# Expert pairs packed without free places, VectorE products from tile 215, and gathers and row sums on a common pace

**Trace summary.** The page is one execution under the profiler, slowest core; times in us unless marked ns, Lnnn a source line. Parts: engine busy times, 40 slices in busy tenths (PEclk is TensorE's granted clock), DMA queues, the critical chain, the costliest instruction groups (busy, mean ns, idle before and its releaser), DMA issues.

```text
span 965.6 us, 19412 instructions
## 1 busy us (share of the span) xinstructions
PE 797.0 (83%) x6988; PEld 502.4 (52%) x6988; DVE 849.4 (88%) x679; ACT 589.9 (61%) x943; POOL 564.3 (58%) x378
## 2 busy tenths in 40 slices
PE   2967954697674998999898889899889986898998
PEld 2625632253232665666566566666566653454556
DVE  7699699999996998999978888999889989999862
ACT  3572126433353887788767777788678865565751
POOL 5000528775585765665655565676556658877760
PEclk9979986687555999999998998999899977799899
DMA  9659604635546999999999999999999999346443
GB/s 331 231 193 342 223 22 153 218 115 177 153 122 191 266 289 278 300 288 291 259 274 266 283 246 270 280 282 301 276 281 277 289 260 209 97 122 181 115 112 97
DMA packets 178126, 216.29 MB, mean 224 GB/s; under 512 B 50641, under 2 KB 137554, under 8 KB 177810
## 3 DMA queue, kind: packets, MB, share of 16 engines
q1 hardware_dynamic: 168818, 189.88, 70.0%
q0 software_dynamic: 9216, 25.18, 8.3%
HBM read 143.56 MB, written 71.30 MB: 223 GB/s over the span
## 4 chain that ended last, share of the span: by engine, by line
PE 30%; SPq 14%; DVE 10%; POOL 9%; issue 8%; DMA 7%; ACT 5%; POOLq 0%; DVEq 0%
PE ps L1320 12%; DVE H L1182 7%; DMA WE<-w_exp_dram 5%; PE ps L1331 4%; POOL WE L701 4%; PE ps L1390 4%; SPq L466 4%; PE ps L1436 4%; SPq L515 3%; SPq L520 3%; ACT ps L842 3%; DVE U L1159 3%; POOL XG L701 2%; PE ps L1398 2%; PE ps L1452 1%
## 5 line engine op out<-in xcount | busy, mean ns | idle before, releaser
L1182 DVE TENSOR_TENSOR_SCAN H<-ps,U 128x1024 f32<-128x1024 f32 x256 | 581.4, 2283 | 42.6 <-ACT ps L842 38.6
L842 ACT ACTIVATE ps<-ps,Acur 128x1024 f32<-128x1024 f32 x256 | 278.9, 1090 | 168.4 <-PE ps L1331 165.0
L679 POOL TENSOR_TENSOR U<-X,B 128x1024 f32<-128x1024 f32 x98 | 232.8, 2376 | 177.7 <-DMA X<-g_d 121.6
L1320 PE MATMUL ps<-H,CB 128*32 128x128 f32 x4096 | 246.2, 395 | 0.0
L1331 PE MATMUL ps<-PK,sel 24*128 24x512 bf16 x828 | 150.3, 429 | 86.7 <-DVE H L1182 61.6
L1320 PEld LDWEIGHTS ps<-H,CB 128*32 128x32 f32 x4096 | 138.6, 128 | 84.6 <-issue 34.6
L1331 PEld LDWEIGHTS ps<-PK,sel 24*128 24x128 bf16 x828 | 42.5, 92 | 195.7 <-issue 184.6
L665 POOL DMA_INDIRECT xg_d<-XN,slot x96 | 98.6, 1027 | 67.9 <-DVE slot L1139 27.7
L679 POOL TENSOR_TENSOR U<-GS,B 128x1024 f32<-128x1024 f32 x49 | 117.1, 2390 | 16.6 <-DVE H L1182 14.4
L1390 PE MATMUL ps<-XT,WE 128*128 128x128 f32 x640 | 93.0, 292 | 21.8 <-DMA WE<-w_exp_dram 21.7
L1390 PEld LDWEIGHTS ps<-XT,WE 128*128 128x128 f32 x640 | 87.8, 204 | 33.0 <-issue 29.8
(11 more groups left out here) (190 smaller groups left out, 771.8 us busy)
## 6 DMA issues: line engine op xcount, KB each, us to landing
X<-g_d SPq DMA_DIRECT2D x196, 256.0 KB, 6.0
WE<-w_exp_dram SPq DMA_DIRECT2D x160, 256.0 KB, 4.7
xg_d<-CB SPq DMA_DIRECT2D x20, 1024.0 KB, 11.0
XG<-xg_d SPq DMA_DIRECT2D x80, 256.0 KB, 7.0
yg_d<-YO SPq DMA_DIRECT2D x80, 256.0 KB, 6.9
PK<-pk_d SPq DMA_DIRECT2D x64, 128.0 KB, 5.5
pk_d<-H SPq DMA_DIRECT2D x12, 256.0 KB, 3.7
X<-x_dram SPq DMA_DIRECT2D x4, 512.0 KB, 5.5
```

The source lines that it names most:

```text
L679: nc.gpsimd.tensor_tensor(U[:, c % 4, :], rows, B2[:, b * L:(b + 1) * L], ALU.mult).then_inc(u_pool, 1)
L842: nc.scalar.activation(a_tile(c), a_tile(c), ACT.Exp, scale=Acur[:, b, pair:pair + 1]).then_inc(a_ready, 1)
L1182: V.tensor_tensor_scan(H[:, (s // GRP % 2) * GRP + s % GRP, :], a_tile(s), U[:, s % 4, :], 0.0, ALU.mult, ALU.add).then_inc(scan_done, 1)
L1320: ins = mm(o, CB[:, b, 16 * j + i, :], hb[:, :, :, 16 * j + i], start=(i == 0), stop=(i == 15))
```

**Timings so far.**

| | before |
|---|---|
| median of 3 runs | 966.51 us (965.6 to 974.28) |
| profiled execution | 967.35 us, span 965.6 us |
| mean granted TensorE clock | 0.883 |
| DVE busy | 849.4 us (88%) |
| PE busy | 797.0 us (83%) |
| ACT busy | 589.9 us (61%) |
| POOL busy | 564.3 us (58%) |
| HBM | 223 GB/s over the span |

**Computes.**

```python
xn = layernorm(x)
# state space: 256 channels x 64 states, a recurrence over time
dt = softplus(...); B, C = projections of norm(xn)
h[t] = exp(dt[t] * A) * h[t-1] + dt[t] * B[t] * xn[t]
ssm  = (sum_n(h[t] * C[t]) + x * D_param) @ out_proj.T
# experts: shared part, and 6 of 64 routed
shared = relu2(xn @ w_up) @ w_down
routed = sum over 6 experts of route_w * (relu2(xn @ w1[e]) @ w2[e])
out = x + ssm + shared + routed
```

**Patch.** The 80 pairs take all places in a row (REST), so that the last is 12 scans earlier. GpSimd makes products only to tile 214 instead of 226 (LATE). Gathers begin at scan 207 instead of 216, one a scan for four scans, and from scan 211 on are paced at 2.2 for each scan, each batch behind that scan's end; before, all behind the last product came in one row. The sums follow the gathers: what was gathered at a scan is added two scans later, at most to the end of a token tile, instead of three rows in each scan from 225 to 256. The residual is loaded back into XN one token tile each eighth scan from 70 on, instead of one each scan from 208 on.

```diff
--- before.py
+++ after.py
@@ -10,6 +10,7 @@
 
 
 
+import math
 import numpy as np
 import concourse.bass as bass
 from concourse import mybir
@@ -37,15 +38,14 @@
 GRP = 8
 PRE = 1
 NPRE = PRE * SL
-LATE = (BLK - 1) * SL + 3
+LATE = 215
 COMB = 2
-GATHER0 = 216
-EARLY = LATE - 4 - GATHER0
-ROW_AT = [225 + 2 * n for n in range(16)]
+GATHER0 = 207
+PACE = 2.2
 MBUF = 3
 NPAIR = 80
 SLOTS = SL // 2 * (BLK - 1 - PRE)
-REST = 14
+REST = NPAIR + 1
 FIRST = 4
 AHEAD, PER_SCAN = 32, 2
 NMT = 2 * NPAIR
@@ -61,7 +61,7 @@
 PARTS = 3
 ROWS = PARTS * 2 * SUB
 RING = 18
-AGAIN, AGAIN_STEP = 6 * SL + 16, 1
+AGAIN, AGAIN_STEP = 2 * SL + 6, 8
 
 
 def state_space_and_experts(nc, x, xprojT, dtT, vecs, A_l, outT, gateT, gbias, w_up, w_down, w_exp, out):
@@ -349,10 +349,18 @@
 
             return min(AHEAD + PER_SCAN * min(i + 1, SL - GLEAD) + max(i + 1 - SL + GLEAD, 0), TT * TOPK)
 
-        def row_steps(i):
-
-            t = max((t for t in range(TT) if ROW_AT[t] <= i), default=None)
-            return (t, i - ROW_AT[t]) if t is not None and i - ROW_AT[t] < 2 else None
+        def gathers_until(i):
+
+            beside = min(max(i + 1 - GATHER0, 0), LATE - 4 - GATHER0)
+            return min(beside + math.ceil(PACE * max(i + 5 - LATE, 0)), TT * TOPK)
+
+        ROWS_UNTIL = [0] * (GATHER0 + 2)
+        while ROWS_UNTIL[-1] < TT * TOPK:
+            ROWS_UNTIL.append(min(gathers_until(len(ROWS_UNTIL) - 2), ROWS_UNTIL[-1] // TOPK * TOPK + TOPK))
+
+        def rows_until(i):
+
+            return ROWS_UNTIL[min(max(i, 0), len(ROWS_UNTIL) - 1)]
 
         def beyond(it, c):
             return isinstance(it, int) and it * SL + c >= BLK * SL
@@ -375,7 +383,7 @@
 
         def rows_in(s):
 
-            return [(row_steps(s)[0], TOPK // 2 * row_steps(s)[1] + k) for k in range(TOPK // 2)] if row_steps(s) else []
+            return [(n // TOPK, n % TOPK) for n in range(rows_until(s - 1), rows_until(s))]
 
         def sums(t):
 
@@ -383,7 +391,7 @@
 
         def rows_summed_in(s):
 
-            return row_steps(s - 2)[0] if row_steps(s - 2) and row_steps(s - 2)[1] == 0 else None
+            return next((t for t, k in rows_in(s - 1) if k == TOPK - 1), None)
 
         block = ctx.enter_context(nc.Block())
 
@@ -686,11 +694,14 @@
                         for n in due:
                             scatter(n)
 
-                    n = it * SL + s - GATHER0
-                    if n == 0:
+                    i = it * SL + s
+                    if i == GATHER0:
                         for par in range(MBUF):
                             pool.wait_ge(s_mo[par], 16 + 16 * len(range(par, NPAIR, MBUF)))
-                    if 0 <= n < EARLY:
+                    due = range(gathers_until(i - 1), gathers_until(i))
+                    if len(due):
+                        pool.wait_ge(scan_done, i + 1)
+                    for n in due:
                         gather(n)
 
             def gather(n):
@@ -722,7 +733,7 @@
                 body(it)
             body(BLK - 1)
 
-            for n in range(EARLY, TT * TOPK):
+            for n in range(gathers_until(BLK * SL - 1), TT * TOPK):
                 gather(n)
 
 
@@ -927,7 +938,7 @@
             for it in range(PRE, BLK - 1):
                 body(it, True)
             body(BLK - 1, False)
-            for i in range(BLK * SL, ROW_AT[-1] + 3):
+            for i in range(BLK * SL, BLK * SL + 8):
                 if rows_summed_in(i) is not None:
                     keep_sum(rows_summed_in(i))
                 for t, k in rows_in(i + 1):
@@ -1451,7 +1462,7 @@
 
                 return mm(ps[:, t % 7, 0:D], xnT[:, h, t * P:(t + 1) * P], wo[:, h, :], start=(h == 0), stop=(h == 1))
 
-            for i in range(BLK * SL, ROW_AT[-1] + 2):
+            for i in range(BLK * SL, BLK * SL + 8):
                 for t, k in rows_in(i):
                     add_row(t, k)
             y_rows(BLK * 4 - 1, SL - GRP, 0, 16)
```

**Effect.** New time over old: 1.013, so slower.

The kernel became slower: 978.1 us median of 10 runs (969.65 to 992.13) against 964.38 us for the kernel before (10 runs, 958.01 to 974.28). The ratio is 1.013, with a 95% interval of 1.0082 to 1.0179, so about 12.6 us. The forecast was 966 us. The profiled execution after took 984.93 us (span 983.1 us), about 7 us above its median, so the differences between the two traces (17.5 us) are somewhat larger than the typical one (13.7 us between the medians).

The account below looks back on a forecast made before the run. VectorE was taken to lead the pair stage, with PE and the DMA engines close behind. 966.5 + 6 + 8 - 7.5 - 4 gave some 969 us; 966 us was taken since the 6 may be nothing, between 952 and 981.

Parts of the forecast that it names:

- the term of the pair stage: Scans with expert pairs: losing the free places for the DMA queue and loading the residual beside the pairs add 6 us together.
- The rival that the prediction named: Pair stage: DMA really is the limit, 162 scans take 0.13 us more each, 21 us, about 983 us; slower by over 1%: 0.23.
- The products that moved to VectorE: From tile 215 on: nine GpSimd tiles move over, twelve scans times 0.69 us add 8 us.
- The row sums: VectorE's gaps behind PE from the middle of the row sums, about 6 us, roughly halve; some pair stage gaps close: 4 us less together.
- The end: After the last scan: PE starts the last group's state products within a few tenths, not after a late gather: 7.5 us less.

**Why the prediction was wrong.**

The forecast was 966 us with 969 us as the sum of its terms; 978.1 us was measured, against 964.4 us before. The sum pointed to the right side and its terms at the end were nearly right; the term of the pair stage was far too small.

**The failed step: what packing the pairs costs.** The prediction put 6 us on the loss of the free places and the earlier residual loads together, and said that all else cancels since the number of pairs is the same. In the profile the scans 40 to 215, which hold all 80 pairs in both kernels, took 523.8 us instead of 503.2 us; by the medians, 13.7 us for the whole and 3.0 us given back later, it is some 17 us in a typical run. Two runs size the parts: with the pairs packed and nothing else changed the kernel became 1.05% slower (0.44 to 1.66%), about 10 us; with the residual loaded early and nothing else changed it stood at a ratio of 1.0023 (0.9978 to 1.0067), no measurable difference. The reason given for a cost of the residual, that it was loaded before when the DMA queue was half empty, was misread: those loads started from 784 to 813 us, and between 780 and 820 us the DMA share was 0.95. In the profiles neither part explains the whole: to scan 215 packing alone took 3.3 us more and the early residual alone nothing, both in one kernel 20.6 us more. That the residual loads cost more once no place is free fits, but no run put them beside packed pairs with all else as before, so how the loss divides between the two stays open.

**The main cause: the expert weights of the packed pairs come too late.** Up to scan 215 PE waited 36.2 us for them instead of 21.7 us, 14.5 of the 20.6 us. They landed as fast as before (median 4.7 us), so the lateness lies in their starts. SyncE starts all transfers of the stage in one row, and the prediction looked at the DMA engines and never at SyncE. The trace gives what one place of two scans takes it, from weight load to weight load. In the changed kernel with half of the g bytes, where the DMA engines have room, this was 5.23 us with a load of spread parts (start 666.23 to 671.46) and 6.69 us with a group's two stores and a residual load (647.26 to 653.95); the plainest place took 4.55 us in the changed kernel (649.79 to 654.34). Four places need two of the first kind and one of each other kind, (2 x 5.23 + 6.69 + 4.55) / 4 = 5.43 us a place. VectorE needs 2 x 2.29 + 0.67 = 5.25 us. Every fourteenth place, left free, spared SyncE the weight, input and store starts and two register reads, about 0.9 + 0.5 + 0.5 + 1.3 = 3.2 us, or 0.23 us for each place, and without the residual loads (0.5 us each fourth place) SyncE stood at about 5.1 us, just under VectorE. Estimated from these rows, the change moved the slowest row from VectorE to SyncE. This is the row in the changed kernel as profiled, from the timeline of SyncE:

```profile
649.79 0.91 SPq L528 DMA_DIRECT2D WE<-w_exp_dram  x2
650.75 0.44 SPq L518 DMA_DIRECT2D XG<-xg_d  x1
651.23 0.47 SPq L602 DMA_DIRECT2D yg_d<-YO  x1
651.80 1.11 SPq L474 DMA_DIRECT2D X<-g_d  x2
654.34 0.91 SPq L528 DMA_DIRECT2D WE<-w_exp_dram  x2
```

The gap from 652.9 to 654.3 is no idle time: it holds the two reads of expert numbers, instructions of 0.28 and 0.15 us each time with short ones between them, and this view shows only DMA starts.

The estimate ranks the rows; it doesn't give the time. 82 places of 5.43 us are 445 us, and scans 40 to 204 took 479.6 us with half the g bytes and 492.0 us in full, so 35 us and more lie in none of its terms. And with the pairs packed and nothing else changed, PE waited hardly longer for weights than in the kernel before (20.2 against 19.2 us up to about scan 204), so the 10 us of that run aren't seen as late weights.

**What adding and taking away showed.** Reading the expert numbers twice in the kernel before, which adds register instructions to SyncE and not a byte, made it 68 us slower (1032.6 us), and scans 40 to 204 62.5 us longer: SyncE had little slack in that kernel, and beyond it its instructions set the pace. Halving the g bytes took the kernel before to 940.4 us; the changed kernel with the same cut still took 970.5 us, with the DMA engines at a share of 0.82, and its chain of waits ran through SyncE for long stretches. So with room in the DMA engines the changes up to scan 215, packing and early residual together, still cost 37.2 us there; PE was busy 13.6 us more of it and idle 23.6 us more, and its waits for weights rose from nothing to 26.6 us. Bytes alone are not the cause. The other way round, fixed experts in place of the routed ones remove the register reads from SyncE and leave all bytes: the changed kernel went to 966.0 us, 1.0% less by the ratios, and the kernel before to 960.6 us, 0.65% less. SyncE then waited 39.2 us for PE in the changed kernel where it had waited 0.8 us, its weights took 7.0 us to land instead of 4.7 us, and the DMA engines moved 137.7 MB in 479 us, 288 GB/s, the highest rate of this stage in any run but still not enough. So scans 40 to 204 of the changed kernel took 479.6 us with the bytes relieved, 475.8 us with SyncE relieved and 492.0 us with neither. That each of the two rows alone holds the stage near 478 us, and that together they cost more, is the reading that fits these three; it is argued, not shown. How the loss divides between them isn't settled: with fixed experts the two kernels were still about 1% apart (ratios 1.0034 and 0.9935, each known to half a per cent), hardly closer than the 1.3% of the change, and no run relieved both rows at once.

**The rival that the prediction named** for a slower end was DMA engines at their limit, 0.13 us more for each of 162 scans and 983 us. The size was close to the profile (22.2 us in 164 scans, 0.135 us a scan), but the mechanism is at most half of it: if bytes alone had set the pace, halving the g rows would have made both kernels alike, and they stood 30 us apart (970.5 against 940.4 us) at a DMA share of 0.82 and 0.83. Another rival, that packed pairs crowd PE and ScalarE, is not excluded. PE is near the pace too (busy 449.2 of 513.0 us from scan 40 to 215 in the changed kernel with half g bytes), and the 30 us that stayed between the kernels there are what this rival foretold as well. Against it as the bulk stands that PE's added time was idle more than busy, 23.6 against 13.6 us. No run left SyncE and the DMA engines both with room beside packed pairs.

On the starting of transfers the Trainium skill says (DMA: Bandwidth & Descriptors, section Issuing engines are not separate DMA queues) that several issuing engines share the same 16 DMA engines and that using more than one only saves the sequencer's time, "usually small relative to the DMA itself". The trace agrees for one transfer, about 0.4 us to start a weight load against some 4.7 us to land; here six to nine starts and two register reads fall into each place, for which VectorE needs 5.25 us, and their sum is what counts.

**The products that moved to VectorE: right.** The prediction took 8 us for twelve scans that start 3.31 us apart instead of 2.62 us. Scans 215 to 227 took 41.4 us instead of 32.8 us, 8.6 us more.

**The row sums: right in part.** The prediction expected VectorE's gaps behind PE to halve and some gaps of the pair stage to close, 4 us. The products of the row sum stretch waited 1.6 us for PE instead of 7.6 us, and scans 227 to 255 took 6.6 us less; the gaps of the pair stage did not close but grew.

**The end: right in kind, a little too large.** The prediction expected 7.5 us less, since PE would no longer wait for the last gather before the last group's state products. PE now starts them 2.8 us behind the last scan instead of 7.8 us, and the stretch behind the last scan fell by 5.0 us. What is missing is a new wait: ScalarE does a copy of 1.91 us before it empties the bank that PE needs, and PE waited 2.52 us for it.

Together the part behind scan 215 gave back 3.0 us net (6.6 + 5.0 - 8.6), where the prediction had 3.5 us, the closing gaps of the pair stage among them. The pairs turned it into a loss.

**What to carry to other kernels.**

An engine that only starts transfers has a budget as well: add up, for one period of the steady state, every DMA start and every register read of the queue that issues them, and compare the sum with the period of the leading compute engine; a profile that counts them as no busy time hides them. Free places in a steady schedule may be the reserve in which such a row catches up; before they are removed, look for the resource whose need per period lies just under the pace. And test with the cost taken away and with it doubled, in both kernels: halving the bytes alone would here have blamed the DMA engines in one kernel and cleared them in the other. Relieve both suspects in one run too; without that run this case stays open.

**What the runs showed of the hardware that was not expected.**

- One DMA of 512 KB whose source is two rows, each repeated for 64 partitions, in place of two DMAs of 256 KB of one row each, took the changed kernel from 978 to 1671 us and the one before from 965 to 1699 us. With fewer starts and the same bytes the DMA share of the pair stage fell from 1.02 to 0.38 in the changed kernel and the rate from 279 to 122 GB/s. The Trainium skill (DMA: Bandwidth & Descriptors, section Why a DMA increments its semaphore by 16 and not by 1) says that the number of engines that work on a transfer is the largest number up to 16 that divides the slowest dimension larger than 1 of both access patterns; by that rule the merged form, whose source begins with a dimension of 2, runs on two engines. The low share agrees with it; the trace as read here does not name the engine of each packet, so it isn't shown directly.
- A start of a DMA held SyncE for 0.36 to 0.65 us where it ran without a wait, and not for longer with more bytes: 0.62 us for 32 KB and 0.47 us for 256 KB. To read one expert number took instructions of 0.28 and 0.15 us, so two numbers cost more than one start.
